# Attention on 48 stacked rows per head, two heads side by side, one pair of banks for the first pass over the scores

### What does this kernel compute?

```python
# layer 0 (16 heads of 16 features)
scores = jnp.einsum('bhqd,bhkd->bhqk', q, k) / jnp.sqrt(jnp.float32(HD))
scores = scores + bias                          # slope of the head times (key - 511)
scores = jnp.where(causal, scores, jnp.finfo(scores.dtype).min)
attn = jax.nn.softmax(scores, axis=-1)
ctx = jnp.einsum('bhqk,bhkd->bhqd', attn, v)
return ctx @ Wo + bo
# layer 1: no bias and no mask; q, k, v and the output go through x @ W + b + SCALING * (x @ B.T) @ A.T
```

### Which lines change?

- The 16 features of a head stand without padding: 48 rows (hi, hi, lo against hi, lo, hi), then two rows of position bias (layer 0) and two rows for the maximum. Two heads stand side by side, at partitions 0 and 64; a first-pass unit is two matmuls on 64 rows each, and its result fills both banks of `pair_a`. One reduction of 2 x 512 columns takes the place of two of 512.
- `pair_a` is now one slot, not two. A unit begins when the one before it has been read.
- q and k are projected to 256 columns in place of 512, two units of 12 matmuls per sequence in place of eight of 6; ScalarE and VectorE split them from PSUM. The parts go to a DRAM buffer and from there to the stacks. Each stack is held twice, one for each of two successive sequences.
- v is one unit of four query blocks, and so is the output, which moves into slot 7 of the next chunk. The product with the reciprocal denominator moves from VectorE to GpSimd.

```diff
-STACK = 96
-LATE_V = (29, 30, 31)
-QK_SLOTS = (4, 12, 20, 27)
+PROJECT_SLOTS = (8, 16)
+V_SLOT = 24
+OUT_SLOT = 7
+LN_SLOTS = (6, 14)
...
-        stack = [sb(f"{n}_stack", [STACK, G, HG, S], F32R) for n in "qk"]
+        stack = [sb(f"{n}_stack", [P, 2, 2 * G, S], F32R) for n in "qk"]
...
-        ps_a = [sh.pair_a[:, 0], sh.pair_a[:, 1]]
-        ps_b = sh.pair_b
+        slots = [sh.pair_a]
+        ps_scores = sh.pair_b
...
+        def stack_halves(eng, which, b, mt):
+
+            eng.wait_ge(qk_lo_made, 2 * (KT * b + mt) + which + 1)
+            n = KT * b + mt
+            for s, src in enumerate((qk_hi, qk_lo)):
+                eng.dma_start(halves[which, mt, s], src[:, which, mt].bitcast(F32)).then_inc(written[which], 16)
+            eng.wait_ge(written[which], 32 * (n + 1))
+            order = ((1, 0, 0), (0, 0, 1))[which]
+            for half in range(2):
+                for part in range(3):
+                    at = 64 * half + HD * part
+                    src = halves[which, mt, order[part]][64 * half:64 * (half + 1)].rearrange("(c r) s -> r c s", r=HD)
+                    eng.dma_start(stack[which][at:at + HD, b % 2, G * mt:G * (mt + 1)].bitcast(F32),
+                                  src).then_inc(stacked[which][mt], 16)
...
-                    pe.wait_ge(a_taken, unit + 1)
+                def use(unit):
+
+                    if unit >= 1:
+                        pe.wait_ge(a_taken, unit)
+                    return slots[0]
...
-                    ins = pe.matmul(out[:, 0:end], stack[0][:, g, j, q * P:(q + 1) * P], stack[1][:, g, j, 0:end],
-                                    start=True, stop=not causal)
+                    for half in range(2):
+                        rows = slice(64 * half, 64 * half + K_MAX)
+                        ins = pe.matmul(out[:, half, 0:end], stack[0][rows, b % 2, 2 * g + pair, q * P:(q + 1) * P],
+                                        stack[1][rows, b % 2, 2 * g + pair, 0:end], start=True, stop=not causal)
...
-                    dve.tensor_reduce(neg_max[:, side, q, j:j + 1], ps_a[parity][:, 0:k_end(q)], AX.X, ALU.max,
+                    out = neg_max[:, m % 2, q].rearrange("p (h a) -> p a h", a=2)[:, pair]
+                    dve.tensor_reduce(out, slots[0][:, :, 0:k_end(q)], AX.X, ALU.max,
                                       negate=True).then_inc(a_taken, 1)
...
+                    for which in range(2):
+                        act.activation(qk_hi[:, which, mt], slots[0][:, which], ACT.Identity,
+                                       bias=b_col[:, which, mt:mt + 1]).then_inc(qk_hi_made, 1)
...
+                    for which in range(2):
+                        dve.wait_ge(qk_hi_made, 2 * (KT * b + mt) + which + 1)
+                        ins = dve.scalar_tensor_tensor(out=qk_lo[:, which, mt], in0=slots[0][:, which],
+                                                       scalar=b_col[:, which, mt:mt + 1],
+                                                       in1=qk_hi[:, which, mt].bitcast(F32), op0=ALU.add,
+                                                       op1=ALU.subtract).then_inc(qk_lo_made, 1)
+                    dve.wait_ge(qk_lo_made, 2 * (KT * b + mt) + 2)
+                    dve.sem_inc(a_taken, 1)
```

The order of TensorE's work in a chunk is now this (before, in short: a first-pass unit, the second pass, another first-pass unit, then `attend`):

```diff
+                        if b > 0 and t == OUT_SLOT:
+                            output(unit, b - 1)
+                            unit += 1
+                        if b < B - 1 and t in PROJECT_SLOTS:
+                            project(unit, b + 1, PROJECT_SLOTS.index(t))
+                            unit += 1
+                        if b < B - 1 and t == V_SLOT:
+                            project_v(unit, b + 1)
+                            unit += 1
+                        if t < last_slot(b):
+                            assert unit == max_unit(b, t)
+                            max_scores(unit, G * b + (t + LAG) // 8 + 1, (t + LAG) % 8)
+                        scores(m, t % 8)
+                        if t % 2 and G * b * TT + (t - 3) // 2 >= 0:
+                            n = TT * G * b + (t - 3) // 2
+                            attend(n // TT, n % TT)
```

More of the change, by code:

```diff
@@ L1050, in q_start @@
             return k * P if causal else 0
-        n_loads = 9 if causal else 6
-        n_qk_loads = 2 if causal else 5
+        n_qk_loads = 6 if lora else 3
         before = LORA_UNITS if lora else 0
[L1056 to L1075, removed]
+        base = before + 3 + 8 + LAG
+        def last_slot(b):
+            return SLOTS - 8 - LAG if b == B - 1 else SLOTS
@@ new lines, in units_before, with unit_at, max_unit @@
+        def units_before(b, t):
+            n = min(t, last_slot(b))
+            n += t > OUT_SLOT if b > 0 else 0
+            if b < B - 1:
+                n += sum(t > at for at in PROJECT_SLOTS) + (t > V_SLOT)
+            return n
+        def unit_at(b, t):
+            return base + sum(units_before(c, SLOTS) for c in range(b)) + units_before(b, t)
+        def max_unit(b, t):
+            n = unit_at(b, t)
+            n += t == OUT_SLOT if b > 0 else 0
+            if b < B - 1:
+                n += (t in PROJECT_SLOTS) + (t == V_SLOT)
+            return n
@@ L1079, in _ @@
             def _(sp):
-                for n in range(2):
-                    sp.dma_start(wqk[:, n], dram["wqk"][layer][:, n]).then_inc(qk_loaded, 16)
+                sp.dma_start(wqk, dram["wqk"][layer]).then_inc(qk_loaded, 16)
                 if lora:
@@ L1088, in _ @@
+                sp.dma_start(bv[:], dram["bv"][layer]).then_inc(v_loaded, 16)
                 if causal:
[L1089 to L1098, removed]
@@ L1114, in _ @@
[L1114 to L1120, removed]
+                    sp.dma_start(mask_in[:], dram["masks"]).then_inc(mask_loaded, 16)
+                    sp.dma_start(alibi[:], dram["alibi"]).then_inc(mask_loaded, 16)
+                for dst, src in ((wo, dram["wo"][layer]), (bo, dram["bo"][layer]), (den_sel, dram["den_sel"])):
+                    sp.dma_start(dst[:], src).then_inc(o_loaded, 16)
@@ new lines, in stack_max @@
+                def stack_max(m):
+                    b, g = m // G, m % G
+                    sp.wait_ge(max_lo_made, m + 1)
+                    for half in range(2):
+                        for s, src in enumerate((max_hi, max_lo)):
+                            row = 64 * half + max_at + s
+                            sp.dma_start(stack[0][row:row + 1, b % 2, 2 * g:2 * g + 2].bitcast(F32),
+                                         src[2 * half:2 * half + 2].bitcast(F32)).then_inc(max_stacked, 16)
@@ L1122, in _ @@
+                stack_halves(sp, 0, 0, 0)
+                stack_halves(sp, 0, 0, 1)
+                stack_max(0)
+                for b in range(B):
+                    for g in range(G):
+                        if b < B - 1 or g + 1 < G:
+                            stack_max(G * b + g + 1)
+                        if b < B - 1 and g < KT:
+                            stack_halves(sp, 0, b + 1, g)
             @block.gpsimd
             def _(pool):
-                for which in range(2):
-                    pool.memset(stack[which][:].bitcast(F32), 0.0).then_inc(set_up, 1)
@@ L1127, in split_lo @@
[L1127 to L1138, removed]
+                for half in range(2):
+                    row = 64 * half + max_at
+                    pool.dma_start(stack[1][row:row + 2].rearrange("p a c s -> p (a c) s"),
+                                   dram["ones"].bitcast(F32R).unsqueeze(1).to_broadcast([2, 4 * G, S])).then_inc(rows_set, 16)
+                    if causal:
+                        row = 64 * half + bias_at
+                        pool.dma_start(stack[0][row:row + 2].rearrange("p a c s -> p (a c) s"),
+                                       dram["ones"].bitcast(F32R).unsqueeze(1).to_broadcast([2, 4 * G, S])).then_inc(rows_set, 16)
@@ new lines, in _ @@
+                if causal:
+                    pool.wait_ge(alibi_made, 1)
+                    for half in range(2):
+                        for s, src in enumerate((alibi_hi, alibi_lo)):
+                            for par in range(2):
+                                row = 64 * half + bias_at + s
+                                pool.dma_start(stack[1][row:row + 1, par].bitcast(F32),
+                                               src[2 * G * half:2 * G * (half + 1)].bitcast(F32)).then_inc(rows_set, 16)
@@ new lines, in project_v @@
+                def project_v(unit, b):
+                    out = use(unit)
+                    for q in range(TT):
+                        t = slice(q * P, (q + 1) * P)
+                        for kt in range(KT):
+                            ins = split3(pe, out[:, q // 2, q % 2 * D:(q % 2 + 1) * D], x_hi[b % 2][:, kt, t],
+                                         x_lo[b % 2][:, kt, t], wv_hi[:, kt], wv_lo[:, kt],
+                                         start=(kt == 0 and q % 2 == 0), stop=(kt == KT - 1), skip=True)
```

(158 more changed lines are left out.)

477 lines of the change are left out of this document (171 added, 306 removed).

### What does the profiler show before the change?

How to read it: one execution, slowest core, us unless ns; L and a number is a source line. 1 busy time by engine, 2 the same in 40 slices (tenths; PEclk the granted TensorE clock), 3 DMA queues, 4 the chain that set the end, 5 groups by cost and what they waited for, 6 DMA issues and landing times. The chain is left out here.

```text
span 1912.1 us, 28899 instructions
## 1 busy us (share of the span) xinstructions
PE 1571.3 (82%) x9068; PEld 1224.3 (64%) x9068; DVE 1101.3 (58%) x2415; ACT 763.8 (40%) x1200; POOL 609.9 (32%) x626
## 2 busy tenths in 40 slices
PE   5589937899999876996778897489999998868996
PEld 4579925565666566995667896244545453768895
DVE  5655547556656376554555554476676763665553
ACT  2334421344354432443433443125454655533442
POOL 2531354233341154133352132433332310551133
PEclk9689976899999877998788999569999999888998
DMA  5234432121121122452322451221111210322443
GB/s 170 94 97 155 139 110 56 40 57 40 39 54 25 58 95 94 136 158 75 117 89 74 134 161 53 68 74 41 39 40 39 52 26 16 128 79 64 152 145 105
DMA packets 112751, 161.88 MB, mean 85 GB/s; under 512 B 23216, under 2 KB 83904, under 8 KB 112608
## 3 DMA queue, kind: packets, MB, share of 16 engines
q1 hardware_dynamic: 92128, 117.00, 20.0%
q0 software_dynamic: 20480, 43.04, 7.5%
HBM read 76.31 MB, written 54.53 MB: 68 GB/s over the span
## 5 line engine op out<-in xcount | busy, mean ns | idle before, releaser
L1530 DVE TENSOR_REDUCE a_neg_max<-pair_a 128x1 f32<-128x512 f32 (+3 forms) x512 | 292.8, 586 | 89.8 <-PE pair_a L1199 57.5
L1413 ACT ACTIVATE a_probs<-pair_b 128x1024 f32<-128x1024 f32 (+3 forms) x256 | 219.4, 860 | 194.1 <-PE pair_b L1214 102.7
L1196 PE MATMUL pair_a<-a_k_stack,a_q_stack 96*128 96x512 f32 (+3 forms) x512 | 228.4, 457 | 35.5 <-DVE a_k_all L1517 10.8
L415 POOL DMA_INDIRECT f_arena<-sorted_y,f_y_idx x128 | 123.6, 965 | 360.8 <-issue 192.0
L1196 PEld LDWEIGHTS pair_a<-a_k_stack,a_q_stack 96*128 96x128 f32 x512 | 105.2, 205 | 140.9 <-DVE a_neg_max L1530 76.8
L403 POOL DMA_INDIRECT sorted_x<-rows,f_idx x128 | 127.8, 999 | 183.0 <-DVE f_idx L775 147.6
L1211 PE MATMUL pair_b<-a_q_stack,a_k_stack 96*128 96x512 f32 (+3 forms) x512 | 174.5, 413 | 11.0 <-DMA a_q_stack<-a_max_lo 10.3
L75 PE MATMUL pair_a<-f_ws_hi,f_hid_hi 128*128 128x256 f32 x288 | 91.2, 317 | 67.5 <-DVE x L842 31.2
L75 PE MATMUL pair_b<-f_wr_hi,f_xt_hi 128*128 x384 | 138.5, 361 | 0.0
L639 ACT ACTIVATE f_hid_hi<-f_hid 128x512 fp32r<-128x512 f32 x72 | 45.5, 632 | 224.6 <-DVE f_hid L824 224.6
L75 PE MATMUL pair_b<-x_hi,f_ws_hi 128*128 128x512 f32 x288 | 130.0, 451 | 0.3 <-POOL f_ws_lo L395 0.3
(11 more groups left out here) (219 smaller groups left out, 3836.9 us busy)
## 6 DMA issues: line engine op xcount, KB each, us to landing
f_arena<-sorted_x SPq DMA_DIRECT2D x192, 128.0 KB, 2.1
sorted_y<-f_hid SPq DMA_DIRECT2D x96, 256.0 KB, 2.2
f_arena<-in_routed SPq DMA_DIRECT2D x32, 608.0 KB, 3.8
a_q_stack<-a_qk_hi SPq DMA_DIRECT2D x256, 36.0 KB
sorted_x<-zero SPq DMA_DIRECT2D x64, 128.0 KB, 1.7
f_arena<-in_shared SPq DMA_DIRECT2D x18, 384.0 KB, 3.4
a_k_stack<-a_qk_hi SPq DMA_DIRECT2D x128, 36.0 KB
a_k_stack<-a_qk_lo POOLq DMA_DIRECT2D x128, 36.0 KB, 2.0
```

Source lines behind the costliest of these rows:

```text
L415: pool.indirect_dma_start(out=got[:, k % GOT, s], out_offset=None, in_=sh.sorted_y[h], in_offset=bass.IndirectOffsetOnAxis(ap=y_idx[:, s, ...
L1196: ins = pe.matmul(out[:, 0:end], stack[0][:, g, j, q * P:(q + 1) * P], stack[1][:, g, j, 0:end], start=True, stop=not causal)
L1413: act.activation(probs[:, u % PROBS, :, lo:S], ps_b[u % 2][:, :, lo:S], ACT.Exp, scale=float(HD) ** -0.5).then_inc(b_taken, 1)
L1530: dve.tensor_reduce(neg_max[:, side, q, j:j + 1], ps_a[parity][:, 0:k_end(q)], AX.X, ALU.max, negate=True).then_inc(a_taken, 1)
```

### What were the times without the change?

| | |
|---|---|
| time, median of 3 (us) | 1905.11 (1899.79 to 1910.09) |
| profiled execution: time, span (us) | 1913.92, 1912.1 |
| PE busy | 1571.3 us, 82% |
| DVE busy | 1101.3 us, 58% |
| ACT busy | 763.8 us, 40% |
| POOL busy | 609.9 us, 32% |
| mean granted TensorE clock (1 is full speed) | 0.887 |

### Did it help?

New time over old: 1.0786, so slower.

The kernel became slower: 2067.66 us (median of 4, 2051.18 to 2084.14) against 1907.6 us before (median of 4, 1899.79 to 1914.84), a ratio of 1.0786 with a 95% interval of 1.0724 to 1.0848. The ratio is taken from the fast executions alone, and the profiled one after the change, 2084.14 us, was the slow one of the four, so where its stretches are compared, differences of some ten us are not to be trusted.

What follows compares the result with a forecast made beforehand. VectorE, not TensorE's arithmetic, was taken to set the pace in layer 1, with fill and reduction following each other in a single slot. Sum: 1905 + 58 - 30 = 1933 us, range 1885 to 1985.

Steps and rivals of the forecast that it cites:

- 58 for both: Both layers' chunks: 7 to 8 us more per chunk, 55 to 60 over eight, entered as 58 us.
- The step that failed: Layer 1's steady slots: VectorE sets the pace, four reductions filling 2.68 of 3.42 us; shorter stacks buy TensorE little.
- the rivals of the prediction: 1870 us if the old chunk end hid more and projections overlap better; chance of faster by over 0.5% 0.22.
- The slot: Layer 1's single slot: 0.54 + 1.2 + 0.1 gives 1.85 us per slot against 1.71, about 4 us more per chunk.
- a projection: 12 matmuls and three passes before release: 5 us, twice per chunk, about 8 us less than eight small units.
- the output: Output unit in each chunk: 32 matmuls at 0.22 us and an addition, 8 us that block the first pass.
- Layer 0 "about the same" as layer 1: Layer 0's slots, with mask and narrower reductions: about the same as layer 1's 4 us more per chunk.
- 7 to 8 in all: Each chunk's total: 7 to 8 us more, with 7 us put on split of maxima, normalisation and denominators.
- The prologues: Ahead of both layers' loops: no stack clearing, half the projection, 12 units for 24; 30 us credited over both layers.

### Why was the prediction wrong?

The forecast was 1933 us, 28 above the 1905 it started from; the kernel took 2067.66, 160 more than before. The direction was right, and in part for the reason given, the single slot; most of the loss came from elsewhere. In the profiled executions an attention block is read here as its loop, from its first second-pass product to its last addition of the output. Layer 0's loop grew by 89 us and layer 1's by 70, where the forecast had 58 for both. The clock below is the granted TensorE clock, 1 for its upper level of 2.4 GHz and 0.5 for its lower one of 1.2.

- **Main cause: both passes now contract 48 to 52 rows, and TensorE loses time by it.** With that alone put into the old kernel, its order, waits and transfers untouched and 48 rows contracted in place of 96, the kernel took 2164.27 us against 1917.0. It acts in two ways. The first is the alternation with products over 128 rows: each change between the two costs TensorE time that no wait explains. In the old kernel it is 0.58 us from product to product with a mask between on 48 rows, and 0.36 us on 66 and on 96, which do not fit a tile of 64 rows. Layer 0 has masks behind its products: there the old kernel's loop took 343 us on 66 rows and 517 on 48. Leaving the masks out took 57 us off layer 0's loop in the changed kernel and 16 in the old one, so about 41 of the 89 us are the alternation, give or take some ten. The second way is the clock: with 66 rows in the old kernel, and the same number of products and columns, the clock of the loops fell from 0.97 and 0.96 to 0.88 and 0.82, and the kernel took 1970.08 us against 1921.31. In the changed kernel it stood at 0.70 and 0.75. How much of that fall comes from the rows and how much from TensorE's waits for the slot, no run shows: pairs of 50-row products, repeated in those waits, raised the clock to 0.90 in layer 1.
- **The step that failed** said that VectorE and not TensorE's arithmetic sets the pace, so that shorter stacks buy little and the second pass and the product with v hide behind the reduction. In the very two slots that it read, 3.42 us long, the reductions fill 2.68 us and TensorE is busy for 3.35: VectorE waits until TensorE has done its product with v and reaches the next first-pass product. Over the loops before the change TensorE was busy for 298 of 316 and 313.85 of 341 us. Whatever slows TensorE therefore lengthens the loops, and the prediction took every product of the loops at full clock and gave the new tiling no term. At half clock the product with v lasts 1.93 us in place of 1.07, and a slot with it 3.02 us in place of 1.82.
- The Trainium skill, "TensorEngine Tiling (Array Packing)", section "Key Properties", says: "Changing tiling mode (not just tile) drains the TensorE". The trace does not name the tiling, but its times agree, with 0.58 us on 48 rows against 0.36 on 66 and 96; the page gives no price. The rule belonged among the rivals of the prediction.
- **The slot was priced rightly at full clock:** 1.85 us forecast, 1.82 measured; a projection 5 us forecast, 5.25 measured; the output 8 us forecast, 8.57 measured (1721.57 to 1730.14). With the first pass of the changed kernel put back on two banks, layer 1's loop fell from 411 to 375 us, so the single slot is worth about 36 us there, or 23 against the 398 us that the same loop took in another run. That does not add up with the 44 us that fewer rows cost layer 1 in the old kernel (341 to 385 us), since the loop grew by 70. In layer 0 two banks made it worse, 479 us against 405; TensorE then changes its tiling six times per slot in place of four, which fits, but no run isolates it.
- **Layer 0 "about the same" as layer 1** failed first of all by the masks: for each of the four chunks of a block, 4 us more were meant for the slots and 7 to 8 in all, and 22 were measured (89 over four).
- **The prologues were to give back 30 us and cost 19** (69.2 against 62.7 us, and 83.7 against 71.4), a miss of 49 us in the profiled execution. The credit was read from the stretch of 330 to 360 us before the change, of which all but the first ten us lie in the loop already. In layer 1 the ten products that merge the low-rank weights now wait for each other through the single slot, 1.73 us each (1309.26 to 1310.99 and on in the timeline); in layer 0 TensorE waits for k's copy through DRAM until 319.53. These causes are read from the trace; no run isolates them.
- Still open is how the 48 us that remain in layer 0 without masks, and what the single slot leaves of layer 1's 70, divide between the clock and the units that hold the slot (output, projections, v).

### What carries over to other kernels?

Before packing two short contractions side by side, look at what stands between them in TensorE's queue: where products over 128 rows alternated with them, every change of tiling had a price here (0.22 us for two), and half the contraction took longer than the whole one. Before calling an engine the one that sets the pace, see whether it waits: VectorE's reductions filled 2.68 of 3.42 us here, and in the rest it waited for TensorE. Compare the granted clock of the stretch before pricing a matmul by its old duration, and test the narrow contraction alone in the old schedule first: it is a small edit, and here it cost more than the whole change. A profile that calls TensorE busy for the whole of a stretch does not say that it runs at full clock (20.00 of 20 us at 0.50 here).

### What did the runs show of the hardware that was not expected?

- Two products of 48 to 52 rows at partitions 0 and 64 do run at the same time: a pair of 512 columns lasts 0.40 us at full clock behind another (1707.27 in the trace after), where two of 96 rows lasted 0.63 (1341.31 in the trace before) and one 0.40 (1341.78). The Trainium skill, "TensorE: Matmul & The Clock Gate", Part 3, says that row tiles run concurrently; the trace agrees.
- The clock can be at its lower level with TensorE busy without a gap by the profile: 20.00 of 20 us at a granted clock of 0.50 (400 to 420 us), in the changed kernel with its first pass on two banks; the old kernel on 96 rows had 1.00 in the same stretch, busy for 19.75 of 20 us. The Trainium skill, the same page, Part 1, says that a monitor sets the clock by how busy the engine has lately been. The busy time of the profile, whose ends are modelled, did not foretell it here.
- Extra products of equal number and columns left the changed kernel's clock at 0.75 over 48 rows and raised it to 0.94 over 128, in the same loop of layer 1. Extra pairs of 50 rows side by side raised it to 0.90.
